# A cross-attention and mixture-of-experts kernel: another order of TensorE's stages, router logits in four column strips, and VectorE's side pieces behind the maxima of another batch

### What does this kernel compute?

```python
def reference(x, ctx, Wq, Wk, Wv, Wo, shared_up, shared_down, routed_up, routed_down, router_w):
    # q from layernorm(x), k and v from ctx; 16 heads of 16
    attn = softmax(qh @ kh.T / sqrt(16)); x = x + (attn @ vh) @ Wo.T
    xt = layernorm(x).reshape(-1, 256)
    shared = einsum('tse,she->th', gelu(einsum('th,seh->tse', xt, shared_up)), shared_down)
    probs = softmax(xt @ router_w.T)
    topk_p, topk_i = top_k(probs, 4)
    gate = zeros_like(probs).at[arange, topk_i].add(topk_p)
    act = gelu(einsum('th,reh->tre', xt, routed_up)) * gate[:, :, None]
    return x + shared + einsum('tre,rhe->th', act, routed_down)
```

### What was edited?

The list of stages gets another order. R1, LN1 and WS, which stood at the end of a batch and so ahead of the next batch's maxima on VectorE, come directly behind the maxima, at i = 0, 2 and 3 of a group. RK and R2 move from the end of i = 0 to i = 1, ahead of PV, which on VectorE is also behind the maxima. The third piece (XT2, RL or XT) stands between OTR and OT, where it was between OT and OP; MT, the transpose of the maxima, stands between OT and OP. LN2 stays at the end of i = 3. The scatters SC lag the batches by one batch more. The router's logits are computed the other way round: the router's weights, padded with zeros to 32 columns, are the stationary operand, and the four batches of a group go to four strips of 32 rows of one PSUM bank; ScalarE copies them to SBUF, and a new stage RX transposes them into bank 2, from which VectorE takes the maximum.

```diff
@@ -31,7 +31,7 @@
 
 
 ATT_BANKS = {"S": [0, 1, 2, 3], "K0": [4], "K1": [6], "Q0": [4], "Q1": [6], "VA": [4], "VB": [6], "PV": [5], "OTR": [7],
-             "MT": [5], "OT": [7], "XT": [1, 2], "XT2": [1, 2], "RL": [1], "RK": [1], "OP": [0], "ST": [4, 5, 6, 7]}
+             "MT": [5], "OT": [7], "XT": [1, 2], "XT2": [1, 2], "RL": [1], "RX": [2], "RK": [1], "OP": [0], "ST": [4, 5, 6, 7]}
 FFN_BANKS = {"TR": lambda n: [0, 1], "U": lambda n: [2 + n % 2], "DN": lambda n: [4 + 2 * (n % 2), 5 + 2 * (n % 2)]}
 
 
@@ -41,18 +41,25 @@
            ("LN1", 1), ("XT", 1), ("S", 0), ("MT", 0), ("ST", 0)]
     for n in range(B):
         g, i = divmod(n, GT)
-        first, second, third, after = {
-            0: (("K0", g + 1), ("K1", g + 1), ("RK", g - 2), [("R2", g - 2)]),
-            1: (("Q0", g + 1), ("Q1", g + 1), ("XT2", g - 1), [("LN1", g + 2)]),
-            2: (("VA", 2 * g + 2), ("VB", 2 * g + 2), ("RL", g - 1), []),
-            3: (("VA", 2 * g + 3), ("VB", 2 * g + 3), ("XT", g + 2), [("LN2", g), ("R1", g - 1), ("WS", g)])}[i]
-        s = TOPK * (n - 2 * GT - 1)
-        out += [("S", n + 1), ("SC", s), first, ("PV", n), ("SC", s + 1), second, ("OTR", n), ("MT", n + 1), ("OT", n),
-                ("SC", s + 2), third, ("OP", n), ("SC", s + 3), ("ST", n + 1)]
-        out += after
+
+        behind, first, second, third = {
+            0: ([("R1", g - 2)], ("K0", g + 1), ("K1", g + 1), []),
+            1: ([], ("Q0", g + 1), ("Q1", g + 1), [("XT2", g - 1)]),
+            2: ([("LN1", g + 2)], ("VA", 2 * g + 2), ("VB", 2 * g + 2), [("RL", g - 1)]),
+            3: ([("WS", g)], ("VA", 2 * g + 3), ("VB", 2 * g + 3), [("XT", g + 2)])}[i]
+        s = TOPK * (n - 2 * GT - 2)
+        out += [("S", n + 1)] + behind + [("SC", s), first]
+        if i == 1:
+            out += [("RK", g - 2), ("R2", g - 2)]
+        out += [("PV", n), ("SC", s + 1)]
+        if i == 3:
+            out.append(("RX", g - 1))
+        out += [second, ("OTR", n)] + third + [("SC", s + 2), ("OT", n), ("MT", n + 1), ("OP", n), ("SC", s + 3), ("ST", n + 1)]
+        if i == 3:
+            out.append(("LN2", g))
     g = G
-    out += [("RK", g - 2), ("R2", g - 2), ("XT2", g - 1), ("RL", g - 1), ("R1", g - 1), ("RK", g - 1), ("R2", g - 1)]
-    out += [("SC", k) for k in range(TOPK * (B - 2 * GT - 1), TOPK * B)]
+    out += [("R1", g - 2), ("RK", g - 2), ("R2", g - 2), ("XT2", g - 1), ("RL", g - 1), ("RX", g - 1), ("R1", g - 1), ("RK", g - 1), ("R2", g - 1)]
+    out += [("SC", k) for k in range(TOPK * (B - 2 * GT - 2), TOPK * B)]
     last = {"SC": TOPK * B, "S": B, "MT": B, "ST": B, "VA": 2 * G, "VB": 2 * G}
     return [(name, n) for name, n in out if 0 <= n < last.get(name, B if name in ("PV", "OTR", "OT", "OP") else G)]
 
@@ -130,7 +137,8 @@
             return early.enter_context(nc.sbuf_tensor(name, shape, dt))
 
         wqs, wks, wvs, wos = (sa(k, [P, KC, E]) for k in ("wqs", "wks", "wvs", "wos"))
-        wr = sa("wr", [P, KC, NRT])
+        wr = sa("wr", [P, KC, 2 * NRT])
+        lt = sa("lt", [P, P])
         mask = sa("mask", [P, 2])
         neg_half = sa("neg_half", [P, GT])
         sel32 = sa("sel32", [P, 4, P])
@@ -288,7 +296,7 @@
             load_ctx(0)
             for dst, src in ((wks, wk), (wqs, wq), (wvs, wv), (wos, wo)):
                 sp.dma_start(dst[:, :, :], src.rearrange("(c p) n -> p c n", p=P)).then_inc(w_in, 16)
-            sp.dma_start(wr[:, :, :], rw.rearrange("(c p) r -> p c r", p=P)).then_inc(w_in, 16)
+            sp.dma_start(wr[:, :, 0:NRT], rw.rearrange("(c p) r -> p c r", p=P)).then_inc(w_in, 16)
             sp.dma_start(wsh[:, :, :, :], wall_in[:, 0:NSH, :, :]).then_inc(w_in, 16)
             load_x(1)
             load_ctx(1)
@@ -484,11 +492,18 @@
             def RL(g):
                 wait_drained(pe, 1, "XT2", g)
                 wait_drained(pe, 2, "XT2", g)
-                for i in range(GT):
-                    for c in range(KC):
-                        ins = mm(banks[1][:, i * NRT:(i + 1) * NRT], t32[:, c, i * P:(i + 1) * P], wr[:, c, :],
+                wait_free(pe, 1, "RL", g)
+
+                for c in range(KC):
+                    for i in range(GT):
+                        ins = mm(banks[1][32 * i:32 * i + 32, 0:P], wr[:, c, :], t32[:, c, i * P:(i + 1) * P],
                                  start=c == 0, stop=c == KC - 1)
                 ins.then_inc(fill[1], 1)
+
+            def RX(g):
+                wait_drained(pe, 1, "RL", g)
+                wait_free(pe, 2, "RX", g)
+                tr(banks[2][:, 0:P], lt[:, :], ident[:, :]).then_inc(fill[2], 1)
 
             def RK(g):
                 pe.wait_ge(r_mask, g + 1)
@@ -504,7 +519,7 @@
             pe.wait_ge(const_set, 1)
             pe.wait_ge(w_in, 96)
             run(ATT, {"K0": K0, "K1": K1, "Q0": Q0, "Q1": Q1, "VA": VA, "VB": VB, "XT": XT, "S": Sc, "MT": MT, "ST": ST,
-                      "PV": PV, "OTR": OTR, "OT": OT, "OP": OP, "XT2": XT2, "RL": RL, "RK": RK})
+                      "PV": PV, "OTR": OTR, "OT": OT, "OP": OP, "XT2": XT2, "RL": RL, "RX": RX, "RK": RK})
 
             def TR(t):
                 pe.wait_ge(xr_in[t % 3], 16 * (t // 3 + 1))
@@ -607,13 +622,18 @@
                 wait_filled(act_e, 7, "OT", n)
                 ac(ot[:, :, :].rearrange("p c s -> p (c s)"), banks[7][:, 0:E], ACT.Copy).then_inc(drain[7], 1)
 
+            def RL(g):
+                wait_filled(act_e, 1, "RL", g)
+                ac(lt[:, :], banks[1][:, 0:P], ACT.Copy).then_inc(drain[1], 1)
+
             def R1(g):
-                wait_drained(act_e, 1, "RL", g)
+                wait_drained(act_e, 2, "RX", g)
                 wait(act_e, r1, 6 * g)
                 ac(ex[:, :, :], ls[:, :, :], ACT.Exp).then_inc(r_exp, 1)
 
             act_e.wait_ge(const_set, 1)
-            run(ATT, {"K0": K0, "K1": K1, "Q0": Q0, "Q1": Q1, "XT": XT, "XT2": XT2, "ST": ST, "PV": PV, "OT": OT, "R1": R1})
+            run(ATT, {"K0": K0, "K1": K1, "Q0": Q0, "Q1": Q1, "XT": XT, "XT2": XT2, "ST": ST, "PV": PV, "OT": OT, "RL": RL,
+                      "R1": R1})
 
             def TR(t):
                 for c in range(KC):
@@ -649,6 +669,7 @@
                 for j in range(TOPK):
                     v.memset(prob[k][:, :, NRT + j:NRT + j + 1], -1.0 - j)
             v.memset(oneb[:, :], 1.0)
+            v.memset(wr[:, :, NRT:2 * NRT], 0.0)
             v.memset(mask[:, 0:1], 0.0)
             v.memset(mask[:, 1:2], 1.0).then_inc(const_dve, 1)
             dve.wait_ge(const_dve, 3)
@@ -724,13 +745,13 @@
                     ins = v.bn_aggr(mv2[:, i, :], st2[:, i, :])
                 ins.then_inc(ln2_mv, 1)
 
-            def RL(g):
-                lg = banks[1][:, 0:GT * NRT].rearrange("p (i r) -> p i r", i=GT)
-                wait_filled(dve, 1, "RL", g)
+            def RX(g):
+                lg = banks[2][:, 0:P].rearrange("p (i r) -> p i r", i=GT)[:, :, 0:NRT]
+                wait_filled(dve, 2, "RX", g)
                 v.reduce_max(lmax[:, :], lg, AX.X).then_inc(r_max, 1)
                 dve.wait_ge(r_max, g + 1)
                 v.tensor_tensor(ls[:, :, :], lg, lmax[:, :].unsqueeze(2).broadcast_to([P, GT, NRT]), ALU.subtract)\
-                    .then_inc(drain[1], 1)
+                    .then_inc(drain[2], 1)
 
             def R1(g):
                 done = [6 * g]
@@ -792,7 +813,7 @@
                     dve.wait_ge(stage_hi, g + 1)
                     v.tensor_tensor(lo, s, hi.bitcast(F32), ALU.subtract).then_inc(stage_done, 1)
 
-            run(ATT, {"LN1": LN1, "VA": VA, "VB": VB, "S": Sc, "OTR": OTR, "MT": MT, "OP": OP, "LN2": LN2, "RL": RL, "R1": R1,
+            run(ATT, {"LN1": LN1, "VA": VA, "VB": VB, "S": Sc, "OTR": OTR, "MT": MT, "OP": OP, "LN2": LN2, "RX": RX, "R1": R1,
                       "R2": R2, "WS": WS})
 
             done = [0]

```

### What does the profiler show before the change?

How to read it: one execution, slowest core, us unless ns; L and a number is a source line. 1 busy time by engine, 2 the same in 40 slices (tenths; PEclk the granted TensorE clock), 3 DMA queues, 4 the chain that set the end, 5 groups by cost and what they waited for, 6 DMA issues and landing times.

```text
span 2732.4 us, 55120 instructions
## 1 busy us (share of the span) xinstructions
PE 2108.4 (77%) x20672; PEld 1597.0 (58%) x20672; DVE 1561.7 (57%) x4485; ACT 969.8 (35%) x1826; POOL 1748.3 (64%) x1716
## 2 busy tenths in 40 slices
PE   5988889888889888898871999999996544544541
PEld 3666666666666666666650888888894333333321
DVE  3566666666666666656652788888872334334333
ACT  2444344434444444444430555555552110010100
POOL 2357666666666666666646566666666777777776
PEclk8999999999999999999995999999998777777775
DMA  5123232323232232322322777777785655555644
GB/s 200 52 94 103 97 119 84 123 84 119 88 102 94 94 117 83 112 94 94 101 71 95 259 276 273 278 277 277 274 284 183 194 170 178 189 173 174 194 148 135
DMA packets 207222, 420.44 MB, mean 154 GB/s; under 512 B 25585, under 2 KB 124913, under 8 KB 206962
## 3 DMA queue, kind: packets, MB, share of 16 engines
q1 hardware_dynamic: 157810, 282.65, 31.0%
q0 software_dynamic: 49152, 134.28, 14.8%
HBM read 215.50 MB, written 201.33 MB: 153 GB/s over the span
## 4 chain that ended last, share of the span: by engine, by line
PE 38%; DVE 28%; POOL 19%; issue 10%; ACT 4%; DMA 1%; DVEq 0%; POOLq 0%; SPq 0%
POOL gb L1018 17%; DVE ms L691 8%; PE A L432 5%; PE A L354 5%; PE A L471 5%; PE A L555 4%; PE A L533 4%; PE A L515 3%; DVE xl L876 3%; PE A L412 3%; PE A L464 2%; PE A L489 2%; DVE o L706 2%; ACT pr L599 2%; DVE over L868 2%
## 5 line engine op out<-in xcount | busy, mean ns | idle before, releaser
L978 POOL DMA_INDIRECT xs<-xn,idx x512 | 502.5, 981 | 209.1 <-issue 154.3
L1018 POOL DMA_INDIRECT gb<-ys,idx x512 | 489.5, 956 | 174.3 <-issue 174.3
L555 PE MATMUL A<-wsh,act 128*128 128x256 f32 x512 | 179.8, 528 | 320.2 <-DVE yo L911 320.2
L911 DVE SCALAR_TENSOR_TENSOR A<-gb,gw,A 128x256 f32<-128x256 f32 x384 | 153.5, 483 | 417.1 <-DMA gb<-ys,idx 417.1
L630 ACT ACTIVATE act<-A 128x512 f32<-128x512 f32 x208 | 124.4, 598 | 746.4 <-PE A L533 746.4
L599 ACT ACTIVATE pr<-A 128x512 f32<-128x512 f32 x512 | 264.4, 602 | 337.8 <-PE A L436 323.4
L691 DVE TENSOR_REDUCE ms<-A 128x4 f32<-128x512 f32 x512 | 316.8, 681 | 83.8 <-PE A L412 83.0
L555 PEld LDWEIGHTS A<-wsh,act 128*128 128x128 f32 x512 | 139.0, 279 | 356.8 <-issue 327.8
L1000 POOL TENSOR_TENSOR hl<-act,hh 128x512 fp32r<-128x512 f32 x144 | 186.8, 1297 | 146.1 <-DVE hh L882 146.1
L555 PE MATMUL A<-wt,hh 128*128 128x256 f32 x1152 | 242.0, 293 | 0.0
L515 PE MATMUL A<-ident,xr 128*128 128x128 f32 x1408 | 185.4, 275 | 62.1 <-DMA xr<-xs 50.5
(11 more groups left out here) (155 smaller groups left out, 4389.6 us busy)
## 6 DMA issues: line engine op xcount, KB each, us to landing
xr<-xs SPq DMA_DIRECT2D x144, 512.0 KB, 3.7
ys<-yo SPq DMA_DIRECT2D x144, 512.0 KB, 3.8
xb<-in_x SPq DMA_DIRECT2D x32, 512.0 KB, 5.4
cg<-in_ctx_t SPq DMA_DIRECT2D x32, 512.0 KB, 4.0
yd<-xb SPq DMA_DIRECT2D x32, 512.0 KB, 3.1
x2d<-xn SPq DMA_DIRECT2D x32, 512.0 KB, 3.3
xr<-x2d SPq DMA_DIRECT2D x32, 512.0 KB, 6.7
yr<-yd SPq DMA_DIRECT2D x32, 512.0 KB, 5.6
```

The lines of the kernel that those rows point to most:

```text
L555: ins = mm(dst, h, w, start=k == 0, stop=k == len(passes) - 1)
L978: q.indirect_dma_start(xs, bass.IndirectOffsetOnAxis(ap=idx[:, n, k:k + 1], axis=0), x2[g % 4][:, i, :], None).then_inc(sent[g % 4], 16)
L1018: q.indirect_dma_start(gb[p][:, i, k, :], None, ys, bass.IndirectOffsetOnAxis(ap=idx[:, n, k:k + 1], axis=0)).then_inc(got[p], 16)
```

### How fast was the old version?

| | us |
|---|---|
| Median of 3 runs (lowest to highest) | 2736.13 (2734.22 to 2739.56) |
| The profiled execution, its time and its span | 2734.16, 2732.4 |
| TensorE busy, whole span | 2108.4 (77%) |
| VectorE busy | 1561.7 (57%) |
| ScalarE busy | 969.8 (35%) |
| GpSimd busy | 1748.3 (64%) |
| TensorE busy from 700 to 1350 us | 578.46 of 650 |
| VectorE busy from 700 to 1350 us | 408.89 of 650 |

### What was expected?

The prediction took neither TensorE nor VectorE as saturated in the attention half, with TensorE losing time in waits before MT and OT. It summed -66 + 48 - 12 + 6 = -24 us to 2712 us, range 2672 to 2752.

### Faster or slower?

The kernel now needs 1.3% more time.

| | us |
|---|---|
| Before, median of 6 runs | 2735.17 (2732.11 to 2739.56) |
| After, median of 6 runs | 2772.3 (2771.32 to 2772.95) |
| Ratio, 95% interval | 1.0133 (1.012 to 1.0146) |
| Span of the profiled execution, before and after | 2732.4, 2771.5 |
| First weight cast of the expert half (GpSimd), before and after | 1498.94, 1538.24 |

What follows compares the result with a forecast made beforehand.

Steps and rivals of the forecast that it cites:

- The wait before MT: Attention half, once in four batches: TensorE no longer waits for the split maxima, 66 us less over 32 groups.
- What comes back before OT and OP: Pieces between maxima and division, and OP's copy no longer covered, cost TensorE 1.5 us a group, 48 us.
- The weight splitting, WS: Behind the maxima in a group's last batch: WS and the logits' transpose RX add 0.2 us to TensorE's wait.
- LN1 (forecast 0.65 us a group): Third batch, between maxima and division on VectorE: LN1 is not mostly covered and costs an estimated 0.65 us.
- The clock: TensorE in the attention half: without the long waits, fewer spells at the lower clock, some 12 us back.
- strongest way to the other side: Third batch: TensorE idle about 2.4 us, clock gives nothing back, 36 us more, 2772 us; slower at 0.24.
- The logits in four strips: Third batch: over a microsecond less on TensorE, which would wait for VectorE there anyway, so counted as nothing.
- The scatters: Behind the attention loop: four more scatters, 0.98 us busy and 0.41 idle each, 6 us more.

### Why was the prediction wrong?

**What happened.** The change made the kernel slower by 37 us (2735.17 to 2772.3). The main cause is the first layer norm, LN1, put between the maxima and the division in VectorE's order in the third batch of each group of four. With LN1 alone put back to the end of the second batch, the changed kernel took 2691.29 us, 81.0 us less than the whole change and 43 us less than the kernel before, which took 2734.13 us beside it. The rest of the change, taken together, is a gain. The other way round, with LN1 alone moved, the kernel before took 2890.87 us, 156 us more.

**The pieces add up along one line of runs.** The routing pieces R1, RK and R2 and the weight splitting WS behind the maxima, with the scatters a batch later, took the kernel from 2734 to 2715.76 us. The new logits, with the third piece and MT moved, took it on to 2691.29 us; the place of the third piece (XT2, RL or XT, ahead of OT or behind it) has no part in that, since with it put back too the time was 2692.24 us, and MT's place was not tried by itself. LN1 took it up to 2772.3 us.

**The wait before MT (forecast 66 us less): right.** TensorE had waited 2.04 us in each group for the split maxima before transposing them, and in the changed kernel this wait is nowhere.

**What comes back before OT and OP (forecast 1.5 us a group): the step that failed, in the last batch above all.** The waits before the transpose of the divided output (OT), before the output projection (OP) and before XT grew by 3.24 us a group, from 2.99 to 6.23. Some of that is no loss: in the third batch the shorter logits now stand ahead of OT, so TensorE is done sooner and waits longer for the same division. Less the 0.92 us a group that TensorE saves on the logits, 2.3 us came back where the forecast had 1.5. That makes some 26 us over 32 groups, and the clock, below, makes as much again; together they are most of the 60 us by which the forecast missed (estimates from these means).

**Where it came back.** By batch the changed kernel takes 1.86 and 0.13 us less, then 0.78 and 2.09 us more. The forecast, apart from the clock, had 2.07 less, then 0.65, 0.65 and 0.2 more, so the miss lies in the last batch. In the first batch R1 is not covered by the long projections: it still runs when the first transpose is done, and OT's wait grew from 0.28 to 1.07 us. In the last batch the forecast saw neither a bank nor a copy in the way. Three things are in its 2.09 us, less 0.66 us that OT waits no longer: XT waits 0.71 us until VectorE has read the router's logits out of PSUM bank 2; XT's two copies on ScalarE then stand ahead of the copy that the output projection needs, 0.91 us; and ST and the scores start the batch at the lower clock, 0.75 us. With the logits' transpose in bank 0 the changed kernel took 2742.51 us, 29.8 us less, so the shared bank is the second cost.

**The weight splitting, WS (forecast 0.2 us together with the logits' transpose): mis-sized.** It is most of what holds the bank, since it stands in VectorE's order ahead of the read of the logits: XT waits 1.28 us where a weight is split and 0.18 us where none is. Behind the maxima WS costs more than it did ahead of them. In the kernel before, the wait before MT was 0.81 us longer with it (2.43 against 1.62); with the routing pieces and WS alone moved, the wait before OT in the last batch is 1.06 us longer (1.76 against 0.70). So by its waits WS has no part in the 18 us that these pieces gained together; it was not moved alone.

**LN1 (forecast 0.65 us a group): mis-sized.** It cost 2.64 us a group, 44.44 against 41.80 with it put back. VectorE has about 1.5 us free while TensorE forms ST and the scores, and LN1's 1.8 us had been nearly all in it; behind the maxima they lie bare. 1.38 us of the 2.64 are the wait before OT, 1.87 against 0.49, and nearly all the rest is TensorE at the lower clock. The third batch hides this: it takes 10.92 us where it took 10.14, about what the forecast had, but with LN1 put back it takes 9.08. The shorter logits would have given a microsecond there, and LN1 ate it.

**The clock (forecast to give 12 us back): the wrong way.** A stretch at the lower level, 1.2 GHz in place of 2.4, followed the wait before MT in 14 of 29 groups and stood behind the third batch in 8; after the change it was none behind the first and 25 behind the third. TensorE's ST, score and output projection stages together take 15.50 us a group where they took 15.05. The prediction had named this as its strongest way to the other side, with TensorE idle for 2.4 us in the third batch and a time of 2772 us. The waits there were 2.23 us (1.87 before OT and 0.36 before OP) and the time 2772.3 us, but the agreement is partly luck: that sum put the loss in the third batch, which takes only 0.78 us more, and left out the waits of the last. What was wrong was to think the clock would hold. The Trainium skill, page "TensorE: Matmul & The Clock Gate", section "HAM oscillation — how this bites in real kernels", describes a kernel whose recurring waits send TensorE back to half its clock each time, so that the next burst starts slow. The traces agree with the pattern, at shorter waits than the 3 to 5 us of that kernel. In the kernel before, OT waited 0.95 us in the third batch and the next batch began slowly in 8 of 29 groups; with LN1 alone moved behind the maxima it waits 2.32 us, and in 29 of 29. In the changed kernel it is 1.87 us and 25 of 29; with LN1 put back 0.49 us and none.

**The logits in four strips (forecast nothing): nothing where LN1 stands behind the maxima, a saving where it does not.** The stage went from 1.71 to 0.65 us, counted up to the start of the next stage, with 0.14 for the added transpose. In the changed kernel OT follows the logits and waits 1.87 us for VectorE, so the old form would have fitted there too, by estimate. With LN1 put back OT waits only 0.49 us, and the third batch is 1.06 us shorter than in the kernel before. The Trainium skill, page "TensorEngine Tiling (Array Packing)", section "When to Use Tiling", advises to swap the stationary and the moving operand and use column strips where the moving side is narrow, with up to four strips. Here the stage alone is 2.6 times faster, and 2.2 times with the added transpose.

**Why LN1 costs more in the kernel before, 156 us against 81.** In part this is the logits stage too. With LN1 alone moved there, the old form took 2.49 us on average in place of 1.71, and in the 11 of 29 groups where all of it ran at the lower clock 3.44 us, from its first matmul to the end of its last. That is 0.78 us a group, some 25 us by estimate; where the rest of the difference comes from was not tried.

**The scatters (forecast 6 us): right.** From the last layer norm to the start of the expert half it is 5 us longer, four scatters at 0.96 us and 0.30 idle.

**What stays open.** The length of a wait alone does not say whether the clock falls. OT waited 1.87 us in the third batch in two kernels, the changed one and the one with the logits' transpose in bank 0, with a lower clock behind it in 25 and in 13 of 29 groups. With the third piece put back it waited longer, 2.44 us, and the clock fell in 20 of 29, in 7 of which it was back by the next ST. What else decides was not isolated. Nor was LN1 put back together with the logits' transpose in bank 0, so the 81.0 and the 29.8 us are not shown to add up; both contain the lower clock behind the third batch.

### What carries over to other kernels?

A side piece on an in-order engine belongs where that engine waits for its input anyway, and not merely behind the result that is wanted soonest: ask for each slot what comes after the piece and who waits for that. Of four pieces moved by one rule, three together gained 18 us and the fourth lost 81, and by its waits one of the three lost too, so such moves are timed one by one. A new user of a PSUM bank brings a wait to every later user of it, and the engine that empties it may be the one with the longest queue.

### What did the runs show of the hardware?

- The clock made a small wait dear. In the kernel before with LN1 alone moved, 1.4 us more of waits in a group came with 3.7 us more of TensorE's own time, at a granted clock of 0.88 from 700 to 1350 us; with LN1 back in the changed kernel it was 1.00.
- It goes by more than the wait next to it. With the logits' transpose in bank 0, XT's wait of 0.71 us in the fourth batch was gone and all waits of a group were 0.55 us shorter. The lower clock behind the third batch then fell from 25 to 13 of 29 groups, with the third's own wait unchanged.
- Eight fp32 matmuls (16 in the records) with 32 stationary and 128 moving columns, in four column strips, took 0.64 us, where eight with 128 stationary and 16 moving columns took 1.86.
